# Routing tiles of 112 rows, and another order of shares, ranks and the rows' copy

### What does this kernel compute?

```python
x = x + conv_block(ln_c(x))                       # not touched
t = to_tokens(x)                                  # 32 * 196 = 6272 tokens of 256 numbers
def ffn(x, router_w, expert_weights):             # x = ln_t(t), E = 32, TOP_K = 2
    logits = einsum('bsh,eh->bse', x, router_w)
    rw = softmax(logits, axis=-1).reshape(T, E)
    vals, idx = top_k(rw, TOP_K)
    w_masked = zeros_like(rw).at[arange(T)[:, None], idx].set(vals)
    # out = sum over experts e of (x * w_masked[:, e]) @ expert_weights[e]
t = t + ffn(ln_t(t), router_w, expert_weights)
x = from_tokens(t)
x = x + squeeze_excite(ln_c(x))                   # starts in the stretch where the experts' rows come back
t = to_tokens(x)
t = t + heads_ffn(ln_t(t))                        # the last 850 us or so, not touched
```

### Which lines change?

It has two parts. The routing tiles have 112 rows (`RS`) instead of 98: a group of two chunks (784 tokens) is 7 tiles instead of 8, and the fourth tile lies across both chunks. So the normalised chunk is kept in a buffer of a whole group (`vr`), the turned rows and gathered rows are kept by tile, and the second chunk of a group turns the tile across once more when the rows come back. Beside that, three pieces change places: the shares of the two choices are computed ahead of the slots of the same group (before: in the next step), the ranks ahead of the variance on TensorE, and the copy of the rows ahead of the inverse on ScalarE.

```diff
+        GC = 2
+        GS = 7
+        RS = GC * CH // GS
+        NT = T // GC * GS
+        SLOT = sbd("SLOT", [RS, NT, 2], U32)
+        P12 = sbd("P12", [RS, NT, 2])
...
+        def tiles_of(t):
+            return [t // 2 * GS + i for i in (range(0, 4) if t % 2 == 0 else range(4, GS))]
+        def turned_in(t):
+            return [t // 2 * GS + i for i in (range(0, 3) if t % 2 == 0 else range(3, GS))]
+        def half_of(t, k):
+            return turned_in(t)[2 * k:2 * k + 2]
+        def scattered(t):
+            return 16 * 2 * sum(len(turned_in(u)) for u in range(t % XB, t, XB))
...
-        xnb = sbr("xnb", [SUB, XB, NSUB, C])
+        xnb = sbr("xnb", [RS, XB, 4, C])
+        vr = [xv[:, 1].rearrange("p u h c -> p (u h c)").rearrange("p (h x) -> p h x", h=2), sbr("vr", [128, 2, 2 * CH])[:]]
...
+        def dev_of(t):
+            return vr[t // 2 % 2][:, :, t % 2 * CH:(t % 2 + 1) * CH]
...
@@ gpsimd, routing
-                    for s in range(NSUB):
+                    for k, tile in enumerate(turned_in(t)):
                         for j in range(2):
                             eng.indirect_dma_start(
-                                xg_d.ap(), bass.IndirectOffsetOnAxis(ap=SLOT[:, t * NSUB + s, j:j + 1], axis=0),
-                                xnb[:, t % XB, s], None).then_inc(d_sc[t % XB], 16)
+                                xg_d.ap(), bass.IndirectOffsetOnAxis(ap=SLOT[:, tile, j:j + 1], axis=0),
+                                xnb[:, t % XB, k], None).then_inc(d_sc[t % XB], 16)
@@ vector, routing
-                    wait(eng, D["lgd"], t - 1)
-                    eng.tensor_tensor(vv[:, t % 2], of_chunk(t), psM[:, 0:CH].unsqueeze(1).to_broadcast([128, 2, CH]),
+                    wait(eng, D["lgd"], t - 2)
+                    eng.tensor_tensor(dev_of(t), of_chunk(t), psM[:, 0:CH].unsqueeze(1).to_broadcast([128, 2, CH]),
                                       ALU.subtract).then_inc(D["dev"], 1)
...
                     if placing and g >= 0:
+                        shares(g)
                         slots(g)
-                    if not placing and g > 0:
-                        shares(g - 1)
                     if not placing and g >= 0:
                         best(g)
                         second_best(g)
-                shares(NGR - 1)
@@ scalar, routing
-                    if placing and 0 <= n < T:
-                        inverse(n)
                     if placing and g >= 0:
                         wait(eng, D["rows"], g + 1)
                         eng.activation(rows_s[:].rearrange("p i e -> p (i e)"), rows_ps, ACT.Copy).then_inc(D["rowv"], 1)
+                    if placing and 0 <= n < T:
+                        inverse(n)
@@ tensor, routing
+                    pair = half_of(f, half)
+                    for k, tile in enumerate(pair):
+                        cols = slice(tile % GS * RS, (tile % GS + 1) * RS)
...
                         next_tile(g)
+                    if placing and g >= 0:
+                        ranks(g)
                     if placing and 0 <= n < T:
                         variance(n)
-                    if placing and g >= 0:
-                        ranks(g)
@@ the rows come back
-        gath = sbd("gath", [SUB, GB, NSUB * 2, C])
-        yn = sbd("yn", [SUB, 2, NSUB, C])
+        GT = 12
+        gath = sbd("gath", [RS, GT, 2, C])
+        yn = sbd("yn", [RS, 8, C])
...
+        def gathered(c):
+            return 16 * 2 * sum(len(tiles_of(u)) for u in range(c % GB, c + 1, GB))
+        def yn_of(tile):
+            return yn[:, 7 if tile % (2 * GS) == GS + 3 else tile % GS]
...
-                    for s in range(NSUB):
+                    for tile in tiles_of(c):
                         for j in range(2):
-                            eng.indirect_dma_start(gath[:, c % GB, 2 * s + j], None, yg_d.ap(),
+                            eng.indirect_dma_start(gath[:, tile % GT, j], None, yg_d.ap(),
...
-                    for s in range(NSUB):
-                        if s % 2 == 0:
-                            wait(eng, H["y"], 2 * c + s // 2 + 1)
+                    new = tiles_of(c)
+                    tiles = new if c % 2 == 0 else [new[0] - 1] + new
+                    for s, tile in enumerate(tiles):
+                        if tile in (new[0], new[2]):
+                            wait(eng, H["y"], 2 * c + new.index(tile) // 2 + 1)
```

More of the change, by code:

```diff
@@ L1068, in build @@
         bn_coefs("c", 2, 128, gb3)
-        NT = T * NSUB
         yg_d = nc.dram_tensor("yg_d", [TILES * ROWS, C], F32)
@@ L1098, in build @@
         w_moe_s = BIG
-        SLOT = sbd("SLOT", [SUB, NT, 2], U32)
-        P12 = sbd("P12", [SUB, NT, 2])
+        GC = 2
[4 more added lines that the diff above has]
+        P12 = sbd("P12", [RS, NT, 2])
         EID = sbd("EID", [1, TILES], U32)
-        GC = 2
         NGR = T // GC
-        GS = GC * NSUB
         XB = 5
+        def tiles_of(t):
[6 more added lines that the diff above has]
+            return 16 * 2 * sum(len(turned_in(u)) for u in range(t % XB, t, XB))
         r_ctx = ExitStack()
@@ L1112, in build @@
         router_s = sbr("router_s", [128, 2, E0])
[L1113 to L1116, removed]
+        before = sbr("before", [RS, RS])
+        before_r = sbr("before_r", [RS, RS], F32R)
+        iota_i = sbr("iota_i", [RS, E0 + TILES + 1], U32)
+        rev = sbr("rev", [RS, E0])
         tiles_f = sbr("tiles_f", [E0, TILES])
         expert_f = sbr("expert_f", [E0, 1])
-        xnb = sbr("xnb", [SUB, XB, NSUB, C])
[L1120 to L1129, removed]
+        xnb = sbr("xnb", [RS, XB, 4, C])
+        vr = [xv[:, 1].rearrange("p u h c -> p (u h c)").rearrange("p (h x) -> p h x", h=2), sbr("vr", [128, 2, 2 * CH])[:]]
+        dl = sbr("dl", [RS, GS, E0])
+        exa = sbr("exa", [RS, GS, E0])
+        am = sbr("am", [RS, GS, E0])
+        sc2 = sbr("sc2", [RS, GS, E0])
+        MK = sbr("MK", [RS, 2, GS, E0])
+        MS = sbr("MS", [RS, GS, E0], F32R)
+        MM = sbr("MM", [RS, 2, GS, E0])
+        mx = sbr("mx", [RS, 6, GS])
+        sl = sbr("sl", [RS, 2, GS])
+        rows_s = sbr("rows_s", [RS, 2, E0])
         st = sbr("st", [E0, 2, 3])
@@ L1138, in build @@
         psL, psP = psN[:, 0], psN[:, 1]
-        tot_ps, nb_ps, rows_ps = psP[0:E0, 480:481], psP[0:E0, 481:482], psP[0:SUB, 288:288 + 2 * E0]
+        tot_ps, nb_ps, rows_ps = psP[0:E0, 480:481], psP[0:E0, 481:482], psP[0:RS, 288:288 + 2 * E0]
         D = {k: sem(f"d_{k}") for k in ("w", "set", "const", "pre", "relu", "x1", "mean", "dev", "sqr", "var", "log", "rstd", "nrm",
@@ L1189, in _ @@
                 eng.affine_select(out=before[:], in_=before[:], compare_op=ALU.is_ge, fill=0.0, base=-1,
-                                  pattern=[[1, SUB]], channel_multiplier=-1).then_inc(D["set"], 1)
+                                  pattern=[[1, RS]], channel_multiplier=-1).then_inc(D["set"], 1)
                 eng.tensor_copy(rev[:], iota_i[:, 0:E0])
@@ L1200, in _ @@
                     wait(eng, D["ev"], 2 * (t + 1))
-                    for s in range(NSUB):
+                    for k, tile in enumerate(turned_in(t)):
                         for j in range(2):
                             eng.indirect_dma_start(
-                                xg_d.ap(), bass.IndirectOffsetOnAxis(ap=SLOT[:, t * NSUB + s, j:j + 1], axis=0),
-                                xnb[:, t % XB, s], None).then_inc(d_sc[t % XB], 16)
-                for b in range(XB):
-                    eng.wait_ge(d_sc[b], (T - b + XB - 1) // XB * 16 * NSUB * 2)
+                                xg_d.ap(), bass.IndirectOffsetOnAxis(ap=SLOT[:, tile, j:j + 1], axis=0),
+                                xnb[:, t % XB, k], None).then_inc(d_sc[t % XB], 16)
+                for t in range(T, T + XB):
+                    eng.wait_ge(d_sc[t % XB], scattered(t))
             @block.vector
@@ L1219, in many @@
                 def many(i):
-                    return mx[:, i].unsqueeze(2).to_broadcast([SUB, GS, E0])
+                    return mx[:, i].unsqueeze(2).to_broadcast([RS, GS, E0])
                 def residual_in(t):
@@ L1241, in normalise @@
                     wait(eng, D["rstd"], t + 1)
-                    eng.tensor_tensor(vv[:, t % 2], vv[:, t % 2], rs[:].unsqueeze(1).to_broadcast([128, 2, CH]),
+                    eng.tensor_tensor(dev_of(t), dev_of(t), rs[:].unsqueeze(1).to_broadcast([128, 2, CH]),
                                       ALU.mult).then_inc(D["nrm"], 1)
-                revb = rev[:].unsqueeze(1).to_broadcast([SUB, GS, E0])
-                lgs = psL[0:SUB, 0:GS * E0].rearrange("p (s e) -> p s e", e=E0)
+                revb = rev[:].unsqueeze(1).to_broadcast([RS, GS, E0])
+                lgs = psL[0:RS, 0:GS * E0].rearrange("p (s e) -> p s e", e=E0)
                 def best(g):
@@ L1305, in slots @@
                 def slots(g):
-                    pos = psP[0:SUB, 0:GS * E0].rearrange("p (s e) -> p s e", e=E0)
```

(76 more changed lines are left out.)

### Where does the old version spend its time?

The page is one execution under the profiler, slowest core; times in us unless marked ns, Lnnn a source line. Parts: engine busy times, 40 slices in busy tenths (PEclk is TensorE's granted clock), DMA queues, the critical chain, the costliest instruction groups (busy, mean ns, idle before and its releaser), DMA issues. The chain is left out here.

```text
span 2265.4 us, 35459 instructions
## 1 busy us (share of the span) xinstructions
PE 1995.6 (88%) x12482; PEld 1142.2 (50%) x12483; DVE 1334.5 (59%) x2071; ACT 1278.5 (56%) x1634; POOL 932.6 (41%) x700
## 2 busy tenths in 40 slices
PE   6999789999797777398679986999999999999998
PEld 3444355555453565277546654444444444444444
DVE  5666534455455887222258896567776776666633
ACT  2444322222254433022135543999999999999997
POOL 4333121121000477400178841455555555555554
PEclk7999959999899766699869998999999999999999
DMA  2100031121252443377723434899899899999995
GB/s 58 30 24 21 10 107 60 61 72 46 96 211 67 131 139 110 96 210 207 189 72 99 137 104 126 208 230 229 227 232 230 218 233 235 229 231 232 227 237 133
DMA packets 313681, 329.44 MB, mean 145 GB/s; under 512 B 48678, under 2 KB 288886, under 8 KB 313398
## 3 DMA queue, kind: packets, MB, share of 16 engines
q1 hardware_dynamic: 279542, 281.74, 47.3%
q0 software_dynamic: 12288, 25.72, 3.8%
q10 hardware_dynamic: 21696, 19.93, 2.6%
HBM read 227.87 MB, written 99.37 MB: 144 GB/s over the span
## 5 line engine op out<-in xcount | busy, mean ns | idle before, releaser
L2416 ACT ACTIVATE BIG<-psA,b_s 128x1024 f32<-128x1024 f32 x784 | 801.9, 1133 | 42.1 <-PE psA L2351 38.0
L2338 POOL TENSOR_TENSOR BIG<-BIG 128x1024 f32<-128x1024 f32 x147 | 361.6, 2460 | 262.7 <-DVE BIG L2440 262.6
L2351 PE MATMUL psA<-x_r,w_r 128*128 128x512 f32 x1568 | 451.6, 422 | 10.9 <-DMA x_r<-hs_d 9.4
L2440 DVE SCALAR_TENSOR_TENSOR BIG<-psA,b_s,BIG 128x512 f32<-128x512 f32 x392 | 288.9, 748 | 245.3 <-PE psA L2362 225.8
L2351 PEld LDWEIGHTS psA<-x_r,w_r 128*128 128x128 f32 x1568 | 272.4, 189 | 244.0 <-ACT BIG L2416 135.4
L2362 PE MATMUL psA<-BIG,w_s 128*32 128x512 f32 x3136 | 377.7, 599 | 0.6 <-ACT BIG L2416 0.6
L1783 POOL DMA_INDIRECT gath<-yg_d,SLOT x128 | 140.2, 1095 | 213.3 <-POOLq L1539 175.4
L2362 PEld LDWEIGHTS psA<-BIG,w_s 128*32 128x32 f32 x3136 | 85.8, 109 | 187.8 <-issue 120.8
L719 DVE TENSOR_REDUCE b_nm<-psN 112x32 f32<-112x512 f32 x128 | 83.3, 686 | 151.9 <-PE psN L616 151.5
L1203 POOL DMA_INDIRECT xg_d<-xnb,SLOT x128 | 135.3, 1057 | 80.6 <-DVE SLOT L1318 44.0
L557 POOL CAST b_pat_r<-BIG 72x3584 fp32r<-72x3584 f32 x16 | 50.8, 3173 | 224.2 <-PE psN L616 216.8
(11 more groups left out here) (396 smaller groups left out, 3197.3 us busy)
## 6 DMA issues: line engine op xcount, KB each, us to landing
BIG<-wt_d SPq DMA_DIRECT2D x784, 128.0 KB, 4.2
x_r<-hs_d SPq DMA_DIRECT2D x196, 128.0 KB, 3.9
part_d<-BIG SPq DMA_DIRECT2D x46, 512.0 KB, 5.6
xv<-part_d SPq DMA_DIRECT2D x184, 128.0 KB, 3.1
xg_d<-ex SPq DMA_DIRECT2D x64, 264.0 KB, 3.7
xv<-xg_d SPq DMA_DIRECT2D x66, 256.0 KB, 3.2
BIG<-ypad_d SPq DMA_DIRECT2D x140, 120.0 KB
xv<-x SPq DMA_DIRECT2D x64, 196.0 KB, 2.7
```

The source lines that it names most:

```text
L2338: eng.tensor_tensor(gacc[:, w % 2], gacc[:, w % 2], gsum[:, a % 2], ALU.add).then_inc(Q["acc"], 1)
L2351: mm = eng.matmul(psA[FIRST_PAIR[m] % PAIRS_PS][:, b * BLK:(b + 1) * BLK], w1_r[:, m % 16], x_r[:, w % 2, b * BLK:(b + 1) * BLK], start=Tr ...
L2416: eng.activation(hid[:, m % 8], psA[FIRST_PAIR[m] % PAIRS_PS][:], ACT.Gelu, bias=b1_s[:, m % 16:m % 16 + 1]).then_inc(Q["gel"], 1)
L2440: eng.scalar_tensor_tensor(out=dst, in0=bank_pair(use)[:, b * BLK:(b + 1) * BLK], scalar=b2_s[:, g % 4:g % 4 + 1], in1=wb[:, g % 3, b * BL ...
```

### What were the times without the change?

| | before |
|---|---|
| median of 3 runs | 2260.52 us |
| the profiled execution, its own time | 2267.11 us |
| span of the profile | 2265.4 us |
| granted TensorE clock, mean | 0.919 |
| TensorE busy | 1995.6 us, 88% |
| VectorE busy | 1334.5 us, 59% |
| ScalarE busy | 1278.5 us, 56% |
| GpSimd busy | 932.6 us, 41% |

### Did it help?

New time over old: 0.9957, so close to no change.

| | before | after |
|---|---|---|
| median of 10 runs | 2257.69 us (2254.8 to 2265.59) | 2248.22 us (2240.38 to 2254.6) |
| ratio, with its 95% interval | | 0.9957 [0.9943, 0.9971] |
| the profiled execution, its own time | 2267.11 us | 2254.22 us |
| span of the profile | 2265.4 us | 2252.5 us |
| granted TensorE clock, mean | 0.919 | 0.924 |

The account below looks back on a forecast made before the run. The VectorE, TensorE and ScalarE chain was taken to pace the routing, GpSimd 1 us behind, and TensorE to limit the gathers. 2260.5 - 20 - 4 = 2236.5 us; predicted 2237 us, range 2223 to 2251.

Parts of the forecast that it names:

- its sum: Whole kernel: 2260.5 - 20 - 4 = 2236.5 us, from the routing and gather stretches, the expert stretch between keeping its tiles.
- the gains of the stretches, 20 and 4 us: Routing stretch about 20 us shorter (last cast 18 us earlier, tail 2.7 us shorter); gather stretch about 4 us shorter.
- A transfer of 112 rows costs what one of 98 does: GpSimd's scatters: 112 rows cost as much as 98, most taking 952 to 959 ns; a group takes 18.8 us.
- The chain through VectorE, TensorE and ScalarE: Routing: this chain sets the pace at 22.6 us a group; estimated 20 us after, last cast 18 us earlier.
- the tail of scatters: Routing, the group of scatters still to come after the last cast: 2.7 us shorter.
- The later inverse: Routing: later variance and inverse are the change's price, part of it already in the 20 us a group.
- The order does it: Routing: earlier ranks and copy, with shares filling the rest, address VectorE's 2.8 us wait per group; smaller tiles also help.
- Of 20 us of gathers only about 4 come through: Second stretch: 16 fewer gathers save GpSimd 20 us, but TensorE is busy 19.03 of 20 us, so about 4 us.
- The expert stretch keeps its time: Expert stretch between routing and gathers: keeps its tiles, no gain or loss in the sum.
- The way to the other side: Scatters and gathers grow to 1.6 us each, GpSimd sets the routing pace, about 2268 us; chance of slower 0.03.

### Why was the forecast near in its stretches and wrong in its sum?

The main cause of the measured outcome: the change shortened its two stretches by 22 us (17.9 us in the routing, 4.2 us in the gathers), and GpSimd's DRAIN, the instruction that it has at the end of each block of the program and that the other engines wait for, took most of it back. There is one behind the scatters of the routing and one behind the gathers; they grew from 2.67 to 9.20 us and from 3.26 to 11.10 us, 14.4 us together, of which 13.9 us were waited for by all. In blocks of gathers alone this DRAIN took 9.19 us behind 112 transfers and 0.12 us behind 128, with tiles of 98 rows as of 112.

The step of the forecast that failed is its sum: it let the gains of the stretches, 20 and 4 us, come through to the end and charged nothing to the seams at which GpSimd closes its transfers. They cost 14.9 us more by the two profiles. With 1.6 us more in the experts' stretch, -22.1 + 14.9 + 1.6 = -5.6 us is left of the forecast 24. The timed runs gave 9.7 us (6.5 to 12.9), and a second series of the same two kernels 6.5 us (2.5 to 10.6). The 4 us between the profiles and the first of these are not explained; stretches of the same code differ by as much from one execution to the next.

Point by point:

- *A transfer of 112 rows costs what one of 98 does, 0.96 us.* Right and slightly too careful: 942 and 933 ns in the kernel, 933 against 970 ns in gathers alone. But that is not the whole price of a transfer; their number set a second one, in the DRAIN, which the forecast did not look at.
- *The chain through VectorE, TensorE and ScalarE that finds the slots goes from 22.6 to 20 us for a group of two chunks, 18 us in all, and the tail of scatters behind it is 2.7 us shorter.* Nearly: 20.5 us a group (20.3 in a second profile), 14.4 us from the first to the last cast of slots (VectorE's last step before GpSimd scatters a group), 2.8 us in the tail, 0.7 us ahead. The later inverse had a price: between 700 and 980 us VectorE waited 12.1 us for it, against 4.0 us before, and for the rows' copy 3.7 instead of 22.3 us.
- *The order does it, with the smaller groups as a help.* Not as told. With the order alone, on tiles of 98 rows, the casts stayed 22.5 us apart and the kernel took the time of before (ratio 1.0006 [0.9989, 1.0023]): the wait for the rows turned into waits for the mean and the inverse. With the tiles of 112 rows alone, in the old order, they stood 21.4 us apart and the kernel again took the time of before (1.0004 [0.9984, 1.0024]). Only both together gave 20.5 us. The mean granted clock of TensorE from 760 to 880 us was 0.69 of full speed in the profile before, 0.66 with the order alone, 0.73 with the tiles alone and 0.74 with both. So the clock does not part the tiles alone from both; whether it has a share in the order's failing alone was not tried.
- *Of 20 us of gathers only about 4 come through, since TensorE is at its limit there.* Near in size: the gathers themselves, from the first to the last, became 17.9 us shorter (197.5 to 179.6 us), and 4.2 us of that reached the last sum of the experts' rows. That it is so near to 4 is in part luck: the same code took 222.1 us in a second profile, 217.0 us with the tiles alone and 223.4 us with more gathers behind, so the gain is 2.3 to 8.7 us. TensorE was busy 19.53 of 20 us there and GpSimd now waits 15.7 us for VectorE in the gathers, which fits the reason given; no run tested it.
- *The expert stretch keeps its time.* Right within 1.6 us.
- *The way to the other side, scatters and gathers of 1.6 us each,* did not occur: the median one took 1.24 us with the pause to the next, against 1.26 us before. Time did come back through GpSimd, but behind the transfers and not in them.

That the long DRAIN is on the path was shown at one of the two seams: with 16 small gathers more behind the last real one, the DRAIN there fell from 11.10 to 4.24 us and TensorE's wait behind it from 16.0 to 9.3 us. The kernel took 2242.55 us against 2247.01 us of the unaltered change on the same chip, which is the right way but within the noise. At the other seam 16 small gathers ahead of the scatters left the DRAIN at 9.20 us. That it lies on the path there is read from the trace, where every other engine is through and waits for it, and not from a run; and that it is the number of scatters that makes it long is carried over from the gathers alone. The runs inside the kernel show only that it comes with the tiles of 112 rows (9.20 us with the tiles alone) and not with the order (2.67 us with the order alone).

### What carries over to other kernels?

Where a change makes GpSimd's indirect transfers fewer, look at its DRAIN at the end of the block as well as at the transfers: a saving of 16 transfers of 1.24 us was worth 20 us of GpSimd's time, of which the stretches could use a part, and the seam behind them took 6.6 and 8.3 us back. Add up a forecast by stretches and seams, not by stretches alone: at a barrier all engines wait for the one that comes last, here for 6.5 and 7.4 us more. And a part of a change that takes one wait out of a chain can be worth nothing alone, since the next wait stands right behind: here the order gave nothing by itself and 0.9 us a group on top of the tiles.

### What did the runs show of the hardware that was not expected?

- In blocks with nothing but indirect gathers, GpSimd's DRAIN took 82 ns for each transfer since the last full 128: 1.35 us behind 16, 5.27 behind 64, 9.19 behind 112, 9.85 behind 120, 10.34 behind 126, 0.12 behind 128, 0.21 behind 129, 1.43 behind 144. It takes this though all rows had landed, and after 11 us of waiting too (9.19 us). Ahead of the 128th transfer GpSimd paused for 3.7 us.
- Inside the kernels the DRAIN was as long behind 112 scatters (9.20 us), but 2.67 us behind 128, and 9.20 us again behind 16 small gathers and 112 scatters. Why is open.
- The Trainium skill, VectorE: DVE Perf Modes, section The DRAIN you can't avoid, says of the DRAINs that the runtime puts around a kernel on all five engines that they take about 12 ns each. The ones at the end of this kernel's blocks are of the program itself; behind the scatters they took 7 ns on the queue of SyncE, 300 ns on VectorE and 9.20 us on GpSimd, so the 12 ns are no measure for these.
- An indirect gather of 112 rows took 933 ns, less than one of 98 rows (970 ns); one of 128 rows took 946 ns and one of 96 rows 920 ns.
